# Cross-attention and mixture of experts: the place of the keys' low part in VectorE's order

**Profiler page.** The page is one execution under the profiler, slowest core; times in us unless marked ns, Lnnn a source line. Parts: engine busy times, 40 slices in busy tenths (PEclk is TensorE's granted clock), DMA queues, the critical chain, the costliest instruction groups (busy, mean ns, idle before and its releaser), DMA issues.

```text
span 6931.8 us, 126389 instructions
## 1 busy us (share of the span) xinstructions
PE 6599.4 (95%) x33628; PEld 5828.1 (84%) x33629; DVE 3746.5 (54%) x6630; ACT 2568.4 (37%) x4490; POOL 2816.6 (41%) x2655
## 2 busy tenths in 40 slices
PE   4989999999999989998899999999999999999998
PEld 4867777777777778887799999999999999999998
DVE  7658777877787744444444444443444444444442
ACT  2345565656565532222222332232223323332221
POOL 8123323332233213333454444454445454544453
PEclk8999999999999999999899999999999999999999
DMA  3652333233323243332554554454455555554543
GB/s 139 209 198 97 119 119 106 97 119 118 109 96 119 85 143 107 107 108 77 135 135 106 133 133 106 107 136 107 107 135 133 120 123 124 139 136 109 117 110 72
DMA packets 563974, 831.25 MB, mean 120 GB/s; under 512 B 218816, under 2 KB 364865, under 8 KB 563778
## 3 DMA queue, kind: packets, MB, share of 16 engines
q1 hardware_dynamic: 292962, 537.33, 22.8%
q0 software_dynamic: 110016, 292.17, 19.9%
q10 hardware_dynamic: 160928, 0.91, 1.3%
HBM read 589.49 MB, written 250.09 MB: 121 GB/s over the span
## 4 chain that ended last, share of the span: by engine, by line
PE 44%; DMA 2%; DVE 2%; issue 2%; ACTq 1%; ACT 1%; DVEq 1%; SPq 0%; POOL 0%; POOLq 0%
PE d_gate L60 5%; PE d_gate L62 5%; PE d_gate L61 5%; PE d_up L60 5%; PE d_up L61 5%; PE d_up L62 5%; PE d_yps L60 5%; PE d_yps L62 5%; PE d_yps L61 5%; DMA d_raw<-in_L_ffn_down_proj 2%; PE d_hturn L1554 1%; ACT d_w_hi L1469 1%; DVE d_w_lo L67 1%; DVE d_xT_lo L67 1%; ACTq L1378 1%
## 5 line engine op out<-in xcount | busy, mean ns | idle before, releaser
L1429 POOL DMA_INDIRECT d_x<-x1n,d_rows x1088 | 1124.2, 1033 | 357.2 <-issue 318.1
L1439 POOL DMA_INDIRECT out_rows<-d_y,d_slots x272 | 466.4, 1715 | 1494.9 <-issue 863.4
L60 PE MATMUL d_gate<-d_w_hi,d_xT_hi 128*128 x2176 | 764.7, 351 | 68.4 <-DVE d_xT_lo L67 66.2
L61 PE MATMUL d_gate<-d_w_lo,d_xT_hi 128*128 x2176 | 741.1, 341 | 0.0
L62 PE MATMUL d_gate<-d_w_hi,d_xT_lo 128*128 x2176 | 741.1, 341 | 0.0
L61 PE MATMUL d_up<-d_w_lo,d_xT_hi 128*128 x2176 | 737.5, 339 | 0.0
L60 PE MATMUL d_up<-d_w_hi,d_xT_hi 128*128 x2176 | 737.5, 339 | 0.0
L62 PE MATMUL d_up<-d_w_hi,d_xT_lo 128*128 x2176 | 737.5, 339 | 0.0
L1485 ACT ACTIVATE d_xT_hi<-d_turned 128x512 fp32r<-128x512 f32 x544 | 313.8, 624 | 939.0 <-PE d_up L62 506.8
L60 PE MATMUL d_yps<-d_w_hi,d_hT_hi 128*128 x1632 | 647.0, 396 | 1.6 <-DVE d_hT_lo L67 1.6
L62 PE MATMUL d_yps<-d_w_hi,d_hT_lo 128*128 x1632 | 645.0, 395 | 0.0
(11 more groups left out here) (242 smaller groups left out, 16231.2 us busy)
## 6 DMA issues: line engine op xcount, KB each, us to landing
d_raw<-in_L_ffn_gate_proj SPq DMA_DIRECT2D x62, 768.0 KB, 5.1
d_raw<-in_L_ffn_up_proj SPq DMA_DIRECT2D x62, 768.0 KB, 5.0
d_raw<-in_L_ffn_down_proj SPq DMA_DIRECT2D x62, 768.0 KB, 6.6
outT<-b_out SPq DMA_DIRECT2D x129, 256.0 KB, 2.0
c_raw<-outT SPq DMA_DIRECT2D x128, 256.0 KB, 5.0
b_uq_raw<-in_L_xattn_W_uq SPq DMA_DIRECT2D x32, 768.0 KB, 4.5
b_qc_hi<-qcT_hi SPq DMA_DIRECT2D x32, 768.0 KB, 4.3
b_qc_lo<-qcT_lo SPq DMA_DIRECT2D x32, 768.0 KB, 5.8
```

The costliest lines, as they stand in the source:

```text
L60: pe.matmul(out, lhsT_hi, rhs_hi, start=start, stop=False)
L61: pe.matmul(out, lhsT_hi, rhs_lo, start=False, stop=False)
L1429: pool.indirect_dma_start(xg[i % 2][:, n, :], None, x1n.rearrange("t (a d) -> (t a) d", a=QUARTERS), bass.IndirectOffsetOnAxis(rows[i][:, ...
L1439: pool.indirect_dma_start(out, bass.IndirectOffsetOnAxis(slots[i][:, 0:1].bitcast(U32), 0), y[i % 2][:], None, compute_op=ALU.add).then_in ...
```

**Old kernel.**

| what | value |
|---|---|
| time, median of 3 (range) | 6931.76 us (6922.52 to 6933.94) |
| profiled execution: time, span | 6933.41 us, 6931.8 us |
| TensorE (PE) busy | 6599.4 us, 95% |
| VectorE (DVE) busy | 3746.5 us, 54% |
| ScalarE (ACT) busy | 2568.4 us, 37% |
| GpSimd (POOL) busy | 2816.6 us, 41% |
| TensorE, VectorE, ScalarE busy from 1500 to 1700 us (attention) | 191.42, 159.31, 119.65 of 200.00 us |

**Computes.**

```python
# b=2, lq=2048, lk=512, H=16 heads of HD=128, rotary part R=64
q_c, kv_c = q @ W_dq, kv @ W_kvc
q_nope, q_rope = heads(q_c @ W_uq), _rope(heads(q_c @ W_qr))
k_nope, v, k_rope = heads(kv_c @ W_uk), heads(kv_c @ W_uv), _rope(kv_c @ W_kr)
scores = (q_nope . k_nope + q_rope . k_rope) * scale
scores = where(k_ids within LOOKBACK of seg_id, scores, NEG)
attn = softmax(scores)
out = (attn . v) @ W_o
```

**Change tried.** VectorE makes the low part of the next head's keys between the two normalisings, ahead of the low parts of the rotary queries. Nothing changes on the other engines.

```diff
                 turn(n, 2)
                 turn(n, 3)
                 normalise(n, h, 0)
+                do("KN", project)
                 normalise(n, h, 1)
                 do("QR", turned_low)
-                do("KN", project)
                 mask_scores(n, h, odd, 3)
                 do("V", project)
                 normalise(n, h, 2)
```

**Forecast.** The prediction took TensorE to set the attention stage's time, stopping at each head's first scores. It added 74 us (2.3 us in 32 second heads, about nothing in fourth heads) to 6931.8, giving about 7005 us, between 6935 and 7030.

**After the run.** Run time went up by 1.7%.

The kernel takes 7047.88 us (median of four runs, 7044.3 to 7055.36) against 6932.85 us before on the same chip: a ratio of 1.0171, 95% interval 1.0155 to 1.0186. That is 115 us slower, and 43 us more than forecast.

The account below looks back on a forecast made before the run.

Parts of the forecast that it names:

- the rotary low parts would become what TensorE waits for: Attention stage, first scores of a head: TensorE also needs the rotary low parts, which now come last.
- VectorE would stand about 0.84 us for the keys' high part: Heads with a rotary query: normalising ends at 1540.28, the keys' high part at 1541.12, so VectorE stands 0.84 us.
- this costs nothing by itself in the fourth heads: In 31 fourth heads, 0.84 us of standing less up to 1.1 us got back was forecast as about nothing.
- the second rotary low part would meet GpSimd's low part of W_uv: Second head of each job: pushed later, the second rotary low part should meet GpSimd's 2.38 us instruction.
- 2.3 us a stop: Second heads: 0.84 + 2.38 us, less about 0.9 regained by missing earlier GpSimd work, is 2.3 us.
- The whole waiting term: TensorE's added waiting in the attention stage: 2.3 us in 32 second heads, 74 us; fourth heads about nothing.
- the old times: Second head: GpSimd's low part of W_uv was taken to start at 1544.35, just behind the keys' low part.
- the sum: Whole kernel: 6931.8 + 74 us of longer stops in second heads, about 7005 us.
- The opposite case: Delayed operations miss GpSimd's in every such head: gain of 0.3 us in 63 heads, 6913 us; faster given 0.12.

**Why the prediction was right in its cause and wrong in its size.**

The main cause: in the second of every four heads VectorE's rotary low parts now run while GpSimd splits W_uv into its high and its low part, and wait for it, above all for the low part, a 2.66 us instruction. TensorE's first scores of the next head need them, so its stop there grew from 1.15 to 3.74 us in 30 of the 32 jobs, and behind these stops TensorE's granted clock fell to half. Waiting cost 71.2 us and the lower clock 45.6 us of the 116.8 us by which the attention stage grew. With W_uv split one place later in GpSimd's order and the same new order on VectorE the kernel took 6910.08 us, less than the 6924.8 us before the change on the same chip; with the order of before and W_uv split later it took 6933.59 us.

- That the rotary low parts would become what TensorE waits for was right: 59 of the 63 stops in the stage, 137.8 us together, end with them.
- That VectorE would stand about 0.84 us for the keys' high part, which ScalarE makes, was right (0.88 us). That this costs nothing by itself in the fourth heads was also right, and slightly cautious: normalising and the rotary pair there took 0.64 + 1.40 us instead of 1.05 + 1.91, and the stop shrank from 1.17 to 1.00 us.
- That the second rotary low part would meet GpSimd's low part of W_uv was right: it took 2.72 us. The first was late as well, 1.41 us beside GpSimd's cast of W_uv, which the forecast did not have. 2.3 us a stop were forecast, and the stop grew by 2.59 us. The whole waiting term was forecast at 74 us and came to 71.2; that it came so close is in part luck, as longer stops, 30 of them instead of 32, and the uncounted gain in fourth heads offset each other.
- That the two would meet does not follow from the old times, which the forecast took as fixed. GpSimd's low part of W_uv began 3.82 us behind the start of the head's first normalising and not 4.60 us as before, as GpSimd's own instructions ahead of it were shorter (its low part of W_uk took 0.74 us instead of 1.06). By an estimate from these rows, a rotary pair of 1.40 us, begun 2.88 us behind that normalising as it was, would have ended at 4.28 us, ahead of the old start. No run holds GpSimd's start fixed, so what the pair would then have cost is not shown.
- The step that failed is the sum: it took the longer wait for the only price and so had no term for TensorE's clock. Behind all 30 stops of about 3.7 us, the granted clock over the next 5 us was 0.72 or less; behind the stops of up to 1.40 us in the kernel before it was 1.00. TensorE's busy time grew by 45.6 us for the same instructions. These 45.6 us are what lifted the time from about 7005 us out of the forecast range. The trace of the kernel before had one stop of 2.30 us, with a clock of 0.66 behind it, that could have warned.
- The opposite case, in which the moved instructions miss GpSimd's and the kernel gains, is real, but GpSimd's order has to change for it. With W_uv split later the change is worth 6933.59 - 6910.08 = 23.5 us; the forecast had put it at about 19 us.

Which of VectorE's low parts waited: the keys' low part has one operand in PSUM and took 0.68 to 0.70 us all 128 times, whatever GpSimd did beside it; the rotary low part has both in SBUF and waited. The Trainium skill, page "SBUF — State Buffer", section "Who interferes with whom", says that a VectorE instruction with two SBUF inputs contends with a GpSimd instruction that reads SBUF, and that one with at most one SBUF input, outside its two-port modes, does not. The traces agree: the rotary pair of a second head took 4.15 us beside the W_uv split, and 1.40 us with that split one place later in GpSimd's order.

Left open: how long the clock stays low. With the move made in second heads alone, stops of the same length (mean 3.80 us) cost 69.0 us of busy time instead of 45.6, with a clock of 0.50 over the whole 5 us behind 19 of 30. No run separates what differs there, and the two terms of the change, waiting and clock, were told apart by its traces and not by a run that lengthens the stop without GpSimd.

**What to carry to other kernels.**

Before moving a VectorE instruction within a stage, look at what GpSimd runs at its new place, and whether the instruction takes two operands from SBUF: a pair of 1.4 us of work took 4.15 us here. When an order gains on one engine but meets a long instruction of another, move that one too; the same order was 115 us slower with W_uv in its old place and 14.7 us faster with it one place later. And price a longer stop of TensorE at its length and at the clock behind it, which added 45.6 us to 71.2 here.

**What the runs showed of the hardware.**

VectorE and GpSimd, both with work waiting, alternated instruction by instruction. In a second head read in the trace, the ends followed each other as GpSimd's cast of W_uv at 1537.53, the first rotary low part at 1538.08, GpSimd's low part of W_uv at 1540.27, and the second rotary low part at 1540.82 us: each of VectorE's ended 0.55 us behind GpSimd's. With W_uv in one piece the pair took 4.15 us; with W_uv in halves it took 3.08 us, and GpSimd's two halves 3.27 us. Cutting GpSimd's long instruction in two therefore took 1.07 us from VectorE's wait with no work removed.

In the attention stage of six kernels, TensorE's granted clock stayed at 1.00 over the 5 us behind all the stops of up to 1.64 us, and fell behind 20 of 29 stops of 2.61 to 2.85 us and behind all 60 of 3.68 us and more. It did not always fall at once: after one stop of 3.74 us the first scores still ran at full clock for about 1.3 us, and then some 3.4 us passed at 0.50, 1.2 of 2.4 GHz.
